# Finer streams for the attention and a table of PSUM banks in a fused two-layer kernel

### Which function is being tuned?

```python
q = (resid_pre @ Wq.T).reshape(b, s, H, DH)
k = (resid_pre @ Wk.T).reshape(b, s, H, DH)
v = (resid_pre @ Wv.T).reshape(b, s, H, DH)
scores = jnp.einsum('bqhd,bkhd->bhqk', q, k) / math.sqrt(DH)
scores = jnp.clip(scores, -1024.0, 1024.0)
scores = scores + _alibi_mask(H, s, s)[None]
attn = jax.nn.softmax(scores.astype(jnp.float32), axis=-1).astype(q.dtype)
z = jnp.einsum('bhqk,bkhd->bqhd', attn, v)
out = jnp.einsum('bqhd,ohd->bqo', z, Wo.reshape(d, H, DH))
...
x = _layernorm(x + _L0_attn_ref(x, ...))   # softmax attention, the part changed
x = _layernorm(x + _L0_ffn_ref(x, ...))    # ternary layer
x = _layernorm(x + _L1_attn_ref(x, ...))   # linear attention, chunked, with a state
x = _layernorm(x + _L1_ffn_ref(x, ...))    # 8 experts, top 2, and a shared expert
```

### What does the change do?

The single attention stream of TensorE becomes five: J (projections and values), T (turns), S (score tiles), A (attended), O (output projections); ScalarE's highs become J, T, A and W beside S; VectorE's two streams become J, T, A, F (the first layer norm), C (clips), B (biases) and I (inverses), stepped a tile at a time; GpSimd and SyncE get streams of their own for the weights of the first sequence and for the loads. The order strings are new. Waits that were implied by the old order are written out. The banks are picked from a table of one digit for each use.

```diff
     "tensor": dict(
-        first=("HHHHHHHHHHHHHHHHHHHHHHHHHHHHHHHHHHHHHHHHHHHHHHHHHHHHHHHHHHHHHHHHHHHHHHHHHHHHHHHHHHHHHHHHHHHHHHHH"
...
+        first=("JJTTJJTTSSSSAJJOOTJTSTSTJSSATTJJOOTTSJSJASSTTSJOOSJTTSSTJATJSOOTTJSJASSTTSJOOSJTTSSTJATJSOOTTJSJ"
+               "ASSTTSJOOSJTTSSTJATJSOOTTJSJASSTTSJOOSJTTSSTJATJSOOTTJSJASSTTSJOOSJTTSSTJATJSOOTTJSJASSTTSJOOSJT"
...
+    "banks": dict(
+        begin="012345",
+        first=("012345023140253140253124053140253140325410235410235410243150243510423510423510452130452310542310"
...
     def take(pe, *name):
-        n = use[name] = len(use)
-        if n >= BANKS:
-            pe.wait_ge(bank_free[n % BANKS], n // BANKS)
-        return bank[n % BANKS]
+        k = int(next(picks))
+        use[name] = k, uses_of[k]
+        if uses_of[k]:
+            pe.wait_ge(bank_free[k], uses_of[k])
+        uses_of[k] += 1
+        return bank[k]
...
-        def attention(b):
+        def projections(b):
             for n in range(PAIRS * b, PAIRS * (b + 1)):
...
+                B, C = 2 * n + 1, 2 * n + 2
+                for which in range(2):
+                    pe.wait_ge(qk_in[1], 16 * (n + 1))
+                    projection(B, which)
+                    yield
...
+        def turns(b):
+            for hd in range(H0 * b, H0 * (b + 1)):
+                for t in range(T):
+                    turn(hd, t)
+                    yield
+
+        def score_tiles(b):
+            for hd in range(H0 * b + 1, min(H0 * (b + 1) + 1, heads)):
+                for t in range(T):
+                    wait_taken(pe, "q", hd)
+                    wait_taken(pe, "k", hd)
+                    score_tile(hd, t)
+                    yield
+
+        def attentions(b):
+            for hd in range(H0 * b, H0 * (b + 1)):
+                attended(hd)
+                yield
...
         def clip(hd, t):
+            if hd > 0:
+                wait_ready(dve, "t", hd - 1, t)
...
         def add_bias(hd, t):
-            if t == 0:
-                dve.wait_ge(bias_ready, hd + 1)
+            dve.wait_ge(bias_ready, hd + 1)
...
-        def softmax(b):
-            first = H0 * b + 1
...
-            for hd in range(first, min(H0 * (b + 1) + 1, heads)):
-                for half in range(2):
-                    tiles = (2 * half, 2 * half + 1)
-                    for t in tiles:
-                        clip(hd, t)
-                        yield
-                    for t in tiles:
-                        add_bias(hd, t)
-                        yield
-                    for t in tiles:
-                        invert(hd, t)
-                        yield
+        def clips(b):
+            for hd, t in rows_of(b):
+                clip(hd, t)
+                yield
+
+        def add_biases(b):
+            for hd, t in rows_of(b):
+                add_bias(hd, t)
+                yield
```

More of the change, by code:

```diff
@@ L146 @@
     "scalar": dict(
[L147 to L156, removed]
+        first=("XJTTJJJTTWWWWWWXASSJSJSTWWJTTTJSSSATTSJJWWTTSWJWSJWAWTTSJSSJTTSSSATTJJWWTTSJWWSJWAWTTSJSSJTTSSSA"
+               "TTJJWWTTSJWWSJWAWTTSJSSJTTSSSATTJJWWTTSJWWSJWAWTTSJSSJTTSSSATTJJWWTTSJWWSJWAWTTSJSSJTTSSSATTJJWW"
+               "TTSJWWSJATTSJSSJTTSSSATTJJJTTSJSASSJTTTSTSSAS"),
+        middle=("JJTTJTJTXXXXJSAXXSJXSTTSXXXTTXXSJSXJATSJSTJTTJASSXXXXJTSTSXXJTTSXSJATTXSXSJJXTXTSJSAJTTSSXXJJTTS"
+               "SSATSTJXTJTXXJSSAXJXXTSSTJTTSSJATTXXSSJJTTJSSAXJTTSSXXXJTTXXJSSATTSJSTJTJSSAXXJTTSSXSSJTTJSAXXST"
+               "TJXTJTXXJSSAJTTSSJJXXTTSSSATSTXJJJTTJSSAXSSXXXJTTTTSSASS"),
+        last=("XJTTJJTJTXJJSSXXXXATXTXSSSXXTTXXXXSJJXATTSJSJTJTJSXSAXSXXTTJSXTXJTSSXSAXXTTJSXXTJTASSJXXJTTSSXSJ"
+               "TTSJXXSATTXSJXXTJTASJSJXSSTTXSJTTSXJATTXSXSJXJXXTTSJSJATTSXSXJTJTSSXSATTXXJSTXJTXXJSSAJTTSSJJXXT"
+               "TSXSASSTTJJTTXSSJXJXXATTSSJSSTXXTJSXXSTTJATJTSSSASTXTTTXA"),
+        experts_first=("EEEEEXXXXEEXXEEEXXXXXXEEXEEEEEEEXXXXEXXEEXXXEEEXXEEEEXXEEXXXXEXXEEEEEXXXXXXEEXXXXXXXEXEEXXEEEXXE"
                "EXXXXXXXXXXX"),
@@ L170 @@
[L170 to L174, removed]
+        first=("IIXJTTJJTTJCCBCBCABIBIIJJITXCJTTCTBBCIIBCJBAITITJXJCBTTCIBJIJCACBBTITCJICBBIJTTICCBBIIATTJJCBTTC"
+               "IBJIJCACBBTITCJICBBIJTTICCBBIIATTJJCBTTCIBJIJCACBBTITCJICBBIJTTICCBBIIATTJJCBTTCIBJIJCACBBTITCJI"
+               "CBBIJTTICCBBIIATTJJCBTTCIBJIJCACBBTITCJICBBIJTTICCBBIIATTJJCBTTCIBJIJCACBBTITCJICBBIJTTICCBBIIAT"
+               "TJCJBJTTCCBCBBIIAIIJJTCTBTCIBTICCBBIAI"),
@@ L179 @@
     "gpsimd": dict(
[L180 to L187, removed]
+        first=("XXBNNWWWWWWNBNNNWWNNBNNWWWNWNWWBNNNNBNNWWNWWNWWBNNNNBNNWWNWWNWWBNNNNBNNWWNWWNWWBNNNNBNNWWNWWNWWB"
+               "NNNNBNNWWNWWNBNNNNBNNBNNNNNNNN"),
+        middle=("BXNNNBNXNXNNBNXNNBNNXNNXXBNNXNNBNNXNNBNXNXXNNXXBNNXNNXBNNXNNXXBNNXXNNNBNXNNXBNNXXNNXNBNXXNNXBNNX"
+               "NNBNNXXBNNNNNNNN"),
+        last=("XBXXNNBNNNXNXNBNXNNNBNNNXXXNBNXNNXBNNXXNXNNBXXNXNNXBNNXNNXXBNNXXNXNXBNNXNNXXNBNXXNNXBNNXNNBXNNXN"
+               "NBNNNNNNNNNNX"),
+        experts_first="EXEEEEEXEXEEEXEEEEEXXXEEXEXEXXXEXXEEXEEXEXXXXXEXXXXXEXXEXEXEXEXX",
+        experts_middle="EEEEEEEEEEEEEEXEEE",
         experts_last="EEEEEEEEEEEEEEEEE",
@@ L190 @@
     "sync": dict(
-        first="HHHHHHHHHHHHHHHHHHHHHH",
-        middle="HHHHHHHHHHHHHHHHHHHHHHHHHHHHHHHHHXH",
-        last="XHHHXXHHHHHHHHHHHHHHHHHHHHHHHHXX",
+        first="TTWWWWWWWWWWWWWWWWWWWWWWWWWWWWWWWWWWWWWVWQWWQVO",
+        middle="QTTQOVQQOVQQOVQQOVQQOVQQOVQQOVQQVOX",
+        last="XQTQOXVXQQOVQQOVQQOVQQOVQQOVQQOXX",
         experts_first="EEEEEEEEEEEEEEXX",
@@ L197, with bank_picks @@
     ),
-}
+    "banks": dict(
+        begin="012345",
+        first=("012345023140253140253124053140253140325410235410235410243150243510423510423510452130452310542310"
+               "542310534120534210354210354210325140325410235410235410243150243510423510423510452134052134502143"),
+        middle=("123450123405213402514302514035214305240143520135240132041352401325430124351243520435120435120450"
+               "124350214352045320143423240153240315240135420154203154253401235401231542301543210543210543205134"
+               "2051340251342052105234105423105230145230145320143"),
+        last=("502143521034250314502403512405312045312042534125310452310532145032145023014523041253041253041532"
+               "403152403152410235401205342105342015324102540312503125031254310254310251430251340251430423504123"
+               "51042135041235410234513042501350243145012041520145"),
+        experts_first="2031452031452031452031452031452014523014523015423015423015423105423142314025340251340251",
+        experts_middle="340251340251340251340251342051342051340",
+        experts_last="34502134502134502134502134502134",
+    ),
+}
+def bank_picks(orders, batches):
+    middle, experts = batches - 2, batches - 2
+    return (orders["begin"] + orders["first"] + orders["middle"] * middle + orders["last"] + orders["experts_first"]
+            + orders["experts_middle"] * experts + orders["experts_last"])
 def both_blocks(nc, m, y_scratch, weights, tables, result, x_tokens, x_t, w_heads, slopes):
@@ L532, in begin @@
                 score_tile(0, t)
-        def attention(b):
+        def projections(b):
             for n in range(PAIRS * b, PAIRS * (b + 1)):
[L536 to L539, removed]
-                yield
-                turn(A, 0)
-                yield
-                turn(A, 1)
-                yield
-                projection(B, 1)
-                yield
[L547 to L593, removed]
-                project_out(A, (2, 3))
-                yield
-                if more:
-                    wait_taken(pe, "q", C)
-                    wait_taken(pe, "k", C)
-                    score_tile(C, 0)
-                    yield
-                    score_tile(C, 1)
-                    yield
-                attended(B)
-                yield
-                if more:
-                    score_tile(C, 2)
-                    yield
-                    score_tile(C, 3)
-                    yield
-                else:
-                    wait_taken(pe, "z", B)
-                    project_out(B, (0, 1, 2, 3))
@@ new lines, in projections @@
+                B, C = 2 * n + 1, 2 * n + 2
[3 more added lines that the diff above has]
+                    yield
+                for half in range(2):
+                    pe.wait_ge(v_in[n % 2], 16 * (n // 2 + 1))
+                    values(n, half)
+                    yield
+                if C < heads:
+                    for which in range(2):
+                        if n % PAIRS == PAIRS - 1:
+                            pe.wait_ge(xt_split, b + 2)
+                        pe.wait_ge(qk_in[0], 16 * (n + 2))
+                        projection(C, which)
+                        yield
@@ L613, in attention, with outputs @@
+        def outputs(b):
+            last_of_all = H0 * (b + 1) == heads
```

(158 more changed lines are left out.)

141 lines of the change are left out of this document (50 added, 91 removed).

### Where does the old version spend its time?

The page is one execution under the profiler, slowest core; times in us unless marked ns, Lnnn a source line. Parts: engine busy times, 40 slices in busy tenths (PEclk is TensorE's granted clock), DMA queues, the critical chain, the costliest instruction groups (busy, mean ns, idle before and its releaser), DMA issues. The chain is left out here.

```text
span 2400.3 us, 43594 instructions
## 1 busy us (share of the span) xinstructions
PE 2268.6 (95%) x15712; PEld 2009.1 (84%) x15712; DVE 1688.3 (70%) x4318; ACT 1178.7 (49%) x2980; POOL 950.8 (40%) x1275
## 2 busy tenths in 40 slices
PE   6999999999999999999999999899887999999998
PEld 5888888888888888888888888788776888888887
DVE  5887777777777777777777877677655655566564
ACT  4666555655655565456556555555543222222322
POOL 4553433333344333334333333433275343333333
PEclk9999999999999999999999999999999999999999
DMA  5343322222322232232223222222111000000000
GB/s 188 132 158 115 100 77 88 89 80 85 101 80 75 85 115 71 71 115 80 80 71 112 83 72 94 93 71 71 56 60 32 18 19 1 18 19 18 19 7 12
DMA packets 64772, 175.93 MB, mean 73 GB/s; under 512 B 6832, under 2 KB 25904, under 8 KB 64432
## 3 DMA queue, kind: packets, MB, share of 16 engines
q1 hardware_dynamic: 64560, 173.14, 22.2%
HBM read 147.95 MB, written 25.17 MB: 72 GB/s over the span
## 5 line engine op out<-in xcount | busy, mean ns | idle before, releaser
L810 ACT ACTIVATE fused_arena<-fused_bank 128x512 fp32r<-128x512 f32 (+3 forms) x1024 | 495.7, 515 | 464.2 <-PE fused_bank L471 205.1
L1089 DVE TENSOR_TENSOR fused_arena<-fused_bank,fused_arena 128x512 fp32r<-128x512 f32 (+3 forms) x896 | 500.8, 572 | 152.2 <-ACT fused_arena L810 142.5
L471 PE MATMUL fused_bank<-fused_arena 128*128 128x512 f32 x1536 | 409.0, 402 | 28.4 <-DVE fused_masked_scores L1316 16.0
L1464 POOL TENSOR_SCALAR fused_probs<-fused_probs,fused_exp_inverse 128x128 f32<-128x128 f32 (+3 forms) x512 | 276.0, 545 | 397.8 <-DVE fused_exp_inverse L1134 387.4
L471 PEld LDWEIGHTS fused_bank<-fused_arena 128*128 128x128 f32 x1536 | 280.1, 189 | 90.1 <-DVE fused_masked_scores L1316 21.0
L837 ACT ACTIVATE fused_probs<-fused_probs,fused_lowest 128x128 f32<-128x128 f32 (+3 forms) x512 | 284.4, 558 | 127.0 <-DVE fused_lowest L1128 126.4
L488 PE MATMUL fused_bank<-fused_arena 128*128 128x128 f32 (+3 forms) x1536 | 299.9, 329 | 3.4 <-DVE fused_arena L1089 1.5
L1117 DVE TENSOR_SCALAR fused_probs<-fused_bank 128x128 f32<-128x128 f32 (+3 forms) x512 | 237.5, 483 | 77.9 <-PE fused_bank L488 74.0
L507 PE MATMUL fused_bank<-fused_arena 128*128 128x512 f32 (+3 forms) x1536 | 268.4, 323 | 13.5 <-DVE fused_arena L1089 13.3
L507 PEld LDWEIGHTS fused_bank<-fused_arena 128*128 128x128 f32 x1536 | 240.4, 190 | 39.8 <-DVE fused_arena L1089 22.9
L1128 DVE CUSTOM_DVE_ANT_0 fused_probs<-fused_probs,fused_bias 128x128 f32<-128x128 f32 (+3 forms) x512 | 255.7, 522 | 1.4 <-issue 1.4
(11 more groups left out here) (180 smaller groups left out, 3293.4 us busy)
## 6 DMA issues: line engine op xcount, KB each, us to landing
fused_arena<-w_qk_split SPq DMA_DIRECT2D x112, 512.0 KB, 3.3
fused_arena<-w_v_split SPq DMA_DIRECT2D x56, 512.0 KB, 3.3
fused_arena<-w_o_split SPq DMA_DIRECT2D x56, 512.0 KB, 4.5
fused_masked_scores<-in_w_heads SPq DMA_DIRECT2D x16, 512.0 KB, 4.2
w_qk_split<-fused_arena SPq DMA_DIRECT2D x16, 512.0 KB, 5.1
fused_xt_raw<-in_x_t SPq DMA_DIRECT2D x8, 512.0 KB, 4.5
w_v_split<-fused_arena SPq DMA_DIRECT2D x8, 512.0 KB, 5.9
w_o_split<-fused_arena SPq DMA_DIRECT2D x8, 512.0 KB, 6.8
```

The lines of the kernel that those rows point to most:

```text
L471: last = pe.matmul(target[:], weight[:, p[0], at:at + DH], xt[p[1]][:, c], start=(n == 0), stop=(n == 3 * KC - 1))
L810: act.activation(dst, src, ACT.Copy, scale=scale).then_inc(unit_high, 1)
L1089: last = dve.tensor_tensor(dst, src, high_part, ALU.subtract)
L1464: pool.tensor_scalar(p, p, exp_inverse[:, c:c + 1], 1.0, ALU.mult, ALU.mult).then_inc(probs_ready, 1)
```

### What were the times without the change?

| | before |
|---|---|
| median of 3 runs | 2401.34 us (2400.98 to 2402.4) |
| profiled execution's own time | 2402.05 us |
| its span | 2400.3 us |
| TensorE matmul busy | 2268.6 us (95%) |
| VectorE busy | 1688.3 us (70%) |
| ScalarE busy | 1178.7 us (49%) |
| GpSimd busy | 950.8 us (40%) |
| DMA traffic | 175.93 MB, mean 73 GB/s |

### What was expected?

TensorE was taken to bound the attention; 17 us from turns, 10 from the bank table and 6 from low parts made 33 us off 2401.3, or 2368 us, predicted as 2370 us, between 2338 and 2401.

### What happened to the run time?

New time over old: 0.9767, so faster.

The changed kernel takes 2345.82 us (median of 4 runs, 2342.2 to 2347.41) beside 2401.16 us for the kernel before (2400.11 to 2402.4): ratio 0.9767, 95% interval 0.975 to 0.9784, or 55 us less. The profiled execution has a span of 2340.4 us. The forecast was 2370 us, 2338 to 2401.

What follows compares the result with a forecast made beforehand.

Steps and rivals of the forecast that it cites:

- TensorE bounds the attention and only its idle time can be won: Attention: TensorE busy 289.64 of 300 us, VectorE 229.44, ScalarE 171.25; the change gives back TensorE's idle time or nothing.
- the prediction had taken that part as unchanged: Outside the attention: experts and start were forecast as unchanged.
- The turns come just as the normalisation ends; the new order puts more work between, for 17 of 26.2 us: TensorE's attention waits for probabilities GpSimd has still to normalise, 26.2 us: more work between score and turn takes two thirds off.
- The turn taken as the example, at 910.71 us: Attention on TensorE: score tiles begun at 904.00 are turned at 910.71, claimed to come just as the normalisation ends.
- one projection and little else: TensorE before the change: the work claimed to stand between score and turn for a head's first two tiles.
- The table frees projections from the bank that the slow masking holds, 10 of 16.0 us: TensorE's projections behind VectorE's masking of linear attention scores: the bank table gives a bank not held, 10 of 16.0 us.
- Finer clips, biases and inverses bring low parts sooner, 6 of 17.9 us: VectorE stepping a tile at a time: TensorE's waits for low parts ("attended" 12.6, values 5.3 us) fall by 6 us.
- Extra waits cost nothing, as VectorE and ScalarE have idle time: Extra waits of VectorE and ScalarE cost issue time on engines with 20 to 40% idle, taken as nothing.
- The sum of 33 us: TensorE's gains of 17, 10 and 6 us, all on the path, taken off 2401.3 to give 2368 us.
- The way to a slower time that I named: Finer order on VectorE delays single low parts, doubling 17.9 us of waits while other gains fail: about 2419 us; slower 0.20.

### Why the prediction held, and where its sum was short

The kernel went from 2401.2 to 2345.8 us, 55 us less, forecast as 2370 (31 us less). **The cause is that TensorE, the bound engine, waits less in the attention: the table of banks takes 30 us off, the new orders 35 us, and the streams with their written-out waits put 10 us on.** This is a ladder of measured kernels: 2401.3 before, 2411.3 with streams and waits alone (and the change's order of loads), 2381.0 with a table of banks made for the old orders, 2345.8 with the change's orders and its table.

- *TensorE bounds the attention and only its idle time can be won.* Right. It does the same 15712 matmuls, and its last output projection starts 63 us earlier, all of it in gaps above the usual distance of matmuls (216.0 us before, 152.9 after). Behind it some 3 us were given back, where the granted clock was at half for 11 us more; the prediction had taken that part as unchanged.
- *The turns come just as the normalisation ends; the new order puts more work between, for 17 of 26.2 us.* The mechanism is right, and the wait fell from 26.2 to 7.4 us. With the turns of tiles 0 and 1 put one step earlier in the changed kernel, and nothing else, the time rose by 30.2 us, and turns that start within 0.3 us of their normalisation rose from 4 to 81 of 256. The reasons given for it were read wrong in two places. The turn taken as the example, at 910.71 us, was not held: its tile had been normalised at 909.55 us, and TensorE came to it without a gap. And a head's first tile had three score tiles, an "attended" and a projection between its scores and its turn before, not one projection and little else; of the 86 turns that were held before, only 3 were of tile 0. In the change the median distance grew by about 2 us for tiles 0 and 1, of which the later normalisation took back 1.1 and 0.6 us, and by 0.5 and 0.2 us for tiles 2 and 3, where 59 of the 86 held turns were.
- *The table frees projections from the bank that the slow masking holds, 10 of 16.0 us.* Right in kind, mis-sized: with the old orders, the table alone took 30.3 us. It took that wait (18.3 to 3.6 us by the profile's list of waits), but the wait of the values fell as well (5.8 to 2.2 us). The prediction had put the latter down to late low parts; as a choice of banks took it, it was at least in part a bank in use.
- *Finer clips, biases and inverses bring low parts sooner, 6 of 17.9 us.* In part. The waits of "attended" and values fell from 17.9 to 1.5 us, but outputs and projections now wait 7.7 and 7.4 us for low parts (the latter 1.1 before), so low parts in all went from 19.0 to 16.6 us. The softmax itself came no sooner: from scores to normalised probabilities the median of tile 0 went from 3.3 to 4.4 us. What the finer steps do is keep low parts from queueing behind pairs of clips: with VectorE's softmax steps in pairs again in the changed kernel, the low-part waits of outputs, projections and "attended" rose from 16.6 to 30.0 us and the time by 29.2 us. So the finer steps were worth far more beside the new order of TensorE than the 6 us put on them. This loss and the 30.2 us of the earlier turns don't add: all orders together are worth 35.2 us.
- *Extra waits cost nothing, as VectorE and ScalarE have idle time.* Wrong: streams and waits with the old orders cost 10 us (2411.3 against 2401.3). The term left out TensorE: of some 2300 waits more, 764 are on the engine that bounds the kernel. Which of them cost is not shown, and part of the 10 us may be the clock.
- *The sum of 33 us.* This is the step that was short. All named waits of TensorE between 60 and 1660 us did fall from 62.5 to 30.6 us, 32 us, almost what was forecast, but the time fell by 55. That the two totals agree is in part luck: the waits for GpSimd fell by 19 us (17 forecast), those behind the masking by 13 (10), those for low parts by 2 (6). The list of waits counts idle time after the modelled end of the last matmul. A matmul of 512 columns is shown 393 ns long while the next can start 231 ns after it, so the first 162 ns of every gap are inside busy time, and shorter gaps aren't seen at all. Gaps in front of turns were 69.8 us by the distances of starts, where the list of waits had 31.5 (for GpSimd) and 8.5 (for low parts) over the whole span. The Trainium skill, "TensorE: Matmul & The Clock Gate", gives two formulas for a matmul at full clock, one for the latency of a single bf16 matmul (section "Single matmul latency": 379 ns for 512 columns by the formula) and one for the isolated gap from one matmul to the next ("Back-to-back issue gap": about 216 ns). Their difference, an estimate from these two, is 163 ns and agrees with the trace's 162 ns, though these operands are 32 bits wide. For a stream of weight loads and matmuls the same section has about 131 ns at 512 columns; here such a stream has 231 ns, and the measurement decides.

The way to a slower time that I named, single low parts of VectorE coming later and stopping TensorE, exists, though by coarse steps and not by fine ones: low parts came later, and it cost 29 us, when VectorE's softmax was coarse beside the new TensorE order. In the change itself the low-part waits did not rise.

The order has such weight because a turn that waits holds back all that stands behind it. In the traces the scores, turns and "attended" start in exactly the order of the strings, all 1148 steps of them in the changed kernel, so no later one passes a waiting turn. The Trainium skill, on the same page "TensorE: Matmul & The Clock Gate", section "Step-by-step: what each phase is for", says that matmuls stay in program order and only weight loads are pulled ahead; for the matmuls the trace agrees. Nor could more banks replace the table: six for the attention and two for the outputs, each of 2 KB a partition, are in use, and the Trainium skill, page "PSUM — Partial Sum Buffer", section "Specifications (TRN2)", has eight of 2 KiB a partition as the whole; no run here shows more.

What stays open: which of the written-out waits cost the 10 us, how much of them is the clock and how much the new order of SyncE's loads, which of the other engines' orders have a part in the 35 us beside TensorE's and VectorE's, whether a shorter list would give them back beside the new orders, and how the table of banks and the new orders share the gain the other way round, as the new orders can't run with the banks in turn.

### What carries over to other kernels?

When several in-order engines feed one bound engine, their orders are one object: put the consumer a few microseconds behind its inputs, order the producers to match, and judge both together: a new order of one engine alone, each with a table made for it, made the same kernel 6 us (TensorE) and 20 us (VectorE) slower. Buffers taken in strict turn tie a fast user to the slowest release; a fixed table in the order of release costs no instruction and gave 30 us. To size idle time on TensorE, use the distances between starts of its matmuls, as the named waits showed 32 of 55 us, and read the granted clock beside them, as short waits can be followed by stretches at half speed.

### What did the runs show of the hardware?

Some 2300 wait instructions beyond those of before (1032 on ScalarE, 764 on TensorE, 501 on VectorE) came with 10 us on a span of 2400 (with the order of SyncE's loads changed too), though the busy time of VectorE and ScalarE did not rise (1685.8 and 1177.9 us against 1688.3 and 1178.7). With TensorE's order changed alone, two of its waits of 1.43 and 0.69 us within 3 us were followed by 6.8 us at a granted clock of 0.50 (1.2 of 2.4 GHz); around a wait of some 11.5 us for a DMA the clock was at 0.50 for 20.5 us in the kernel before and 27.3 us in the kernel after. Matmuls with a weight load of their own, 128 rows by 128 columns, follow one another every 109 ns for 128 moving columns, 120 ns for 256, 175 ns for 384 and 231 ns for 512 at the full granted clock; a single moving column takes 112 ns. So below 256 columns the size hardly matters.
